# Last cross-attention product of a decoder layer as three rounded products, x loaded into the residual's tile, and a new order of the steps

## The chip, the cores and the metric

The kernel runs on one NeuronCore of a Trainium2 chip. The metric is the device time of one launch in microseconds (us), the median of several runs. TensorE is called PE here, VectorE DVE, ScalarE ACT, GpSimd POOL and SyncE SP, as in the profile.

## The reference

One decoder layer over 32 batches of 224 rows of 512 numbers, all float32. Each of the three parts adds to x:

```python
x = x + self_attention(layernorm(x))                  # 16 heads of 32, times Wff, plus bff
x = x + cross_attention(ctx, layernorm(x))            # one head over 750 rows of context, bv, bo
h = layernorm(x)                                      # router: 2048 keys, the best 8 of each row,
x = x + h + gate * sum(softmax(top8) * values[idx])   # 8 gathered rows of 512, a gate from variance and an MLP
```

The cross attention ends in `probs @ (ctx @ Wv.T + bv) @ Wo.T + bo`. The kernel multiplies the weights out once: `u = probs @ ctx`, and then `u @ m2` with `m2 = Wv.T @ Wo.T`. This last product, 224x512 times 512x512 per batch, is the one that changes.

## The kernel before

**Stages.** The work of a batch is cut into stages that stand for letters: N (statistics of x for the first norm), A (self attention, four groups of four heads), X (cross attention), F (norm and router) and G (sum of the gathered rows). Rows are cut into two tiles of 112 (T = 2, R = 112). All stages run at once on different batches: in round i, stage N works on batch i + 1, A on i, X on i - 1, F on i - 2 and G on i - 3. Rounds 0 to 2 and the last two are written out; the others are a loop on the device. A round before is about 80 us.

**Order.** The tuple ORDER is written out by a planner and holds the steps of one round. Every engine walks through the same tuple and does its own part of each step, in order; between engines only semaphores count. So a step's place in ORDER is its place in the queue of each of the five engines, of SP's transfers and of POOL's too. `("X", "out", 1)` is step `out` of stage X, part 1. LAST is such a list for the time after the last round; there "Z" steps load the sums of the router (`load_agg`), scale them by the gate and add them to `out`.

**PSUM.** A, X and F have 4, 2 and 2 banks. Each product ("fill") takes the next bank of its stage in turn; `wait_free` makes PE wait until the bank's last contents are copied out ("drained").

**Rounded products.** float32 matmuls go through PE as two instructions each. Where `product3` is used, both operands are split into a rounded half `hi` (float32r) and the rest `lo`, and the product is hi·hi + hi·lo + lo·hi, three single instructions. Before, this is done for q, k and v (`qk`, `value`); the router's scores (`f_scores`) use two such products. ACT writes hi, DVE subtracts it to get lo (`lo`, line 820).

**Around the change.** `x_mix` makes u transposed in two parts (two X banks); ACT copies each out (`x_mixed`, line 671) into `uT`, which shares its tile with `xnxT`. `x_out` on PE (line 1191) multiplies with `m2` in float32, one bank for each tile of rows. `x_out` on DVE (line 885) divides by the softmax's sum, adds `x1` and so drains the bank. In the next round `enter` on PE (line 1134) multiplies the self attention's result `oT` by Wff once `("A", "mix", 3)` is drained by ACT; `x_enter` on DVE (line 864) adds `xr`, that is x plus bff, and writes `x1`; `x_norm` makes `xnx` from it, which PE transposes in `("X", "turn", 0)`. x gets into `xr` by an SP load (`next_xr`, line 471, behind step `("X", "enter", 0)`), and bff is added to it by an accumulating transfer of POOL (`bias_x`, line 536, at `("A", "mix", 0)`); both are a round ahead. `bias_x1` adds another bias to `x1` in the same way.

Other transfers on SP's queue: `next_ctx` (line 447) loads 1500 KB of context into `cx` on 125 partitions when the second `x_mix` is done; `spread_moments` (line 459) broadcasts the statistics that `center_lo` on DVE waits for; `store_agg` (line 481) stores the router's sums; `next_xt` (line 465) loads `centered` after `center_lo`.

Of the kernel before, what the change touches and what calls it, by code (L numbers as in the profile page):

```python
# [131 lines left out]
def build(nc, x, ctx, attn_wq_t, attn_wk_t, attn_wv_t, attn_wff_t, attn_bff, x_wk, x_wv, x_bv, x_wq, x_bq,  # L132
# [3 lines left out]
    with stack:  # L136
# [14 lines left out]
        m1, m2 = sb("m1", [P, C * D]), sb("m2", [P, C * D])  # L151
# [27 lines left out]
        xr = sb("xr", [R, T, D])  # L179
# [4 lines left out]
        px = nx[:, :].rearrange("p (t k) -> p t k", t=T)  # L184
        xnxT = sb("xnxT", [P, C, S])
        uT = xnxT
        gT = sb("gT", [P, C, S])
        cx = sb("cx", [P, KC * D])
# [58 lines left out]
        xT_hi, qk_hi, rq_hi = sem("xT_hi"), sem("qk_hi"), sem("rq_hi")  # L247
# [53 lines left out]
        def pipeline(eng, step):  # L301


            def iteration(i):
                batch = {"N": i + 1, "A": i, "X": i - 1, "F": i - 2, "G": i - 3, "W": 0}
                for s, name, arg in with_setup() if isinstance(i, int) and i == 0 else ORDER:
                    b = batch[s]
                    outside = isinstance(b, int) and not 0 <= b < B
                    if (s, name) in step and not outside:
                        step[s, name](b, arg)  # L310
# [33 lines left out]
        staged = [weight(a) for a in (cx, m1, m2)]  # L344
# [5 lines left out]
        bv_rows = uT[:, :, 0:R]  # L350
        m1v, m2v = weight(m1), weight(m2)
# [15 lines left out]
        def halves(w):  # L367
# [3 lines left out]
        late += [xa[:, :, :], va[:, :, :, :].rearrange("p t h d -> p t (h d)"), *halves(wffT), xr[:, :, :]]  # L371
        late += [*halves(weight(m1)), rows_of(big), rows_of(big[:, T * D:]), rows_of(cx), rows_of(cx[:, T * D:]),
                 rows_of(cx[:, 2 * T * D:]), *halves(weight(m2)), x1[:, :, :]]
# [12 lines left out]
        def _(sp):  # L386
# [7 lines left out]
            sp.dma_start(xa[:, :, :], pairs(row(x, 0))).then_inc(x_loaded, 16)  # L394
# [19 lines left out]
            sp.dma_start(xr[:, :, :], tiles(row(x, 0))).then_inc(xr_loaded, 16)  # L414
# [56 lines left out]
            def next_xr(b, _):  # L471
                if isinstance(b, int) and b == B - 1:
# [14 lines left out]
            def load_agg(_, n):  # L487
# [11 lines left out]
                elif k < 17:  # L499
                    wait_drained(sp, "X", FILL["X", "enter", 0] + 1, B - 1)  # L500
                elif k < 19:
                    wait_full(sp, "X", FILL["X", "query", 0] + 1, B - 1)
                elif k < 21:
                    wait_full(sp, "X", FILL["X", "score", 1] + 1, B - 1)
                elif k < 24:
                    wait_full(sp, "X", FILL["X", "mix", 1], B - 1)
                else:
# [7 lines left out]
                          ("N", "spread"): spread_moments, ("N", "center"): next_xt, ("X", "enter"): next_xr,  # L515
# [8 lines left out]
        def _(pool):  # L524
# [11 lines left out]
            def bias_x(b, k):  # L536
                if k == 0:
                    pool.wait_ge(xr_loaded, 16 * (b + 1))
                    apart(pool)
                    pool.dma_start(xr[:, :, :], bff[:, :].unsqueeze(1).to_broadcast([R, T, D]), accum_op=ALU.add)\  # L540
                        .then_inc(xr_biased, 16)
# [40 lines left out]
            pipeline(pool, {("Z", "scale"): add_scaled,  ("A", "mix"): bias_x, ("X", "norm"): bias_x1, ("F", "norm"): add_base,  # L582
# [3 lines left out]
        def _(act):  # L586
# [119 lines left out]

            def log_var(*_):
# [11 lines left out]
            def scale(_, n):  # L719
# [5 lines left out]
                for t in range(T):  # L725
# [5 lines left out]
                           ("W", "split"): split_hi, ("N", "center"): center_hi, ("A", "mix"): mixed,  # L731
# [8 lines left out]
        def _(dve):  # L740
# [47 lines left out]
            def x_moments(b, _):  # L788
                dve.wait_ge(x_loaded, 16 * (b + 1))
# [74 lines left out]
            def x_enter(b, _):  # L864
                dve.wait_ge(xr_biased, 16 * (b + 1))
                for t in range(T):
                    wait_drained(dve, "X", FILL["X", "out", t], b - 1)
                for t in range(T):
# [10 lines left out]
            def x_probs_turned(b, t):  # L879
# [3 lines left out]
                    .then_inc(drained["X"][j % banks["X"]], 1)  # L883

# [103 lines left out]
            def made_m2(_, c):  # L988
                nc.vector.tensor_copy(m2v[:, c, :], made_next()).then_inc(setup_drained, 1)
# [16 lines left out]
            def gates(_, part):  # L1006
                if part == 0:
# [23 lines left out]
                           ("X", "norm"): x_norm, ("X", "score"): x_maxima, ("X", "prob"): x_probs_turned, ("X", "out"): x_out,  # L1031
# [5 lines left out]
        def _(pe):  # L1037
# [153 lines left out]
            def x_out(b, t):  # L1191
                if t == 0:
# [3 lines left out]
                filled("X", job, product(bank("X", job)[0:R, :],  # L1196
                                         [(uT[:, c, t * R:(t + 1) * R], m2v[:, c, :]) for c in range(C)]))
# [129 lines left out]
```

## Time and profile before

| | |
|---|---|
| runs of the kernel before | 2795.46 us median of 3 (2794.47 to 2798.37) |
| profiled execution | 2798.52 us; its span in the trace 2796.7 us, so 1.8 us lie outside the span |
| busy share of the span | PE 94%, DVE 74%, ACT 51%, POOL 25% |
| mean granted clock of TensorE | 0.969 of full speed |

An engine is called busy while an instruction runs; DMA issues and waits are not busy time. The chain of waits is followed backwards from the last instruction to whatever released it. A matmul's shown duration overlaps with the next one; what one of a run costs is read from start to start, or from the length of a piece of the chain.

### The profile page before, as it was taken

To read this page: it belongs to the slowest core of one execution; us is meant where nothing else is said; L and a number is where in the kernel's file an instruction comes from. 1 tells how busy PE (TensorE), PEld (TensorE's weight loads), DVE (VectorE), ACT (ScalarE), POOL (GpSimd) and SP (SyncE) were. 2 spreads that over 40 slices of the span, in tenths; PEclk is the share of its full clock that TensorE was granted. 3 is DMA by queue.
4 is the path that set the end of the run, shared out by engine and by line. 5 is a ranking of instruction groups with operands and counts; after the bars stand their busy time and mean duration, and the time that the engine had idled before them with its cause. 6 is when DMAs were issued, how large, how long until landed. Compare 5 with 4: busy or idle time off the path is not lost.

```text
span 2796.7 us, 55248 instructions
## 1 busy us (share of the span) xinstructions
PE 2628.7 (94%) x18578; PEld 2019.0 (72%) x18578; DVE 2076.5 (74%) x4010; ACT 1429.1 (51%) x4246; POOL 703.7 (25%) x652
## 2 busy tenths in 40 slices
PE   6899999999999999999999999999999999999820
PEld 3578877777788777777887777778877777788610
DVE  3546878777888787778887877788878777877641
ACT  2346545455565454555654545556545555565243
POOL 0001222222222222222222222222222222222345
PEclk8999999999999999999999999999999999999955
DMA  5223454445444544454445444544454445443799
GB/s 176 81 73 78 122 137 105 125 131 135 132 121 122 137 109 121 133 134 131 123 120 137 110 119 134 134 130 125 119 137 113 117 136 134 129 119 106 204 235 177
DMA packets 127779, 360.91 MB, mean 129 GB/s; under 512 B 20721, under 2 KB 25329, under 8 KB 119505
## 3 DMA queue, kind: packets, MB, share of 16 engines
q1 hardware_dynamic: 63730, 198.75, 25.3%
q0 software_dynamic: 64000, 161.52, 24.5%
q8 instruction: 29, 0.48, 0.1%
q14 instruction: 20, 0.16, 0.0%
HBM read 287.70 MB, written 43.15 MB: 118 GB/s over the span
## 4 chain that ended last, share of the span: by engine, by line
PE 92%; DVE 2%; DMA 2%; issue 2%; POOL 1%; ACT 1%; SPq 1%; POOLq 0%; DVEq 0%; ACTq 0%
PE psX L1041 46%; PE psA L1041 19%; PE psF L1041 9%; PE psA L1050 7%; PE psA L1130 4%; PE psA L1107 4%; PE psX L1050 2%; DMA vg<-in_L_ffn_aux_values,idx 1%; PE psF L1050 1%; POOL out L579 1%; POOL vg L562 0%; SPq L391 0%; DMA moments_scratch<-rstd_N 0%; ACT paT L589 0%; DVE top L913 0%
## 5 line engine op out<-in xcount | busy, mean ns | idle before, releaser
L562 POOL DMA_INDIRECT vg<-in_L_ffn_aux_values,idx x512 | 508.3, 993 | 1218.0 <-DVE agg L942 664.5
L626 ACT ACTIVATE pa<-psA,nmax 112x224 f32<-112x224 f32 x1024 | 443.6, 449 | 160.7 <-DVE nmax L844 158.0
L844 DVE TENSOR_REDUCE nmax<-psA 112x4 f32<-112x896 f32 x256 | 267.0, 1085 | 104.4 <-PE psA L1107 104.4
L1041 PE MATMUL psX<-big,gT 128*112 128x375 f32 x1024 | 333.4, 478 | 1.3 <-ACT nx L662 1.0
L942 DVE SCALAR_TENSOR_TENSOR agg<-vg,wt,agg 112x512 f32<-112x512 f32 x420 | 314.6, 749 | 13.7 <-DMA vg<-in_L_ffn_aux_values,idx 0.5
L1041 PE MATMUL psX<-pT,cx 125*128 125x224 f32 x1536 | 307.5, 357 | 0.0
L1041 PEld LDWEIGHTS psX<-pT,cx 125*128 125x128 f32 x1536 | 285.5, 190 | 7.9 <-issue 0.8
L859 DVE TENSOR_TENSOR pa<-pa,rsum 112x896 f32<-112x896 f32 x256 | 279.5, 1092 | 8.8
L589 ACT COPY paT<-psA 112x448 f32<-112x448 f32 x512 | 236.6, 555 | 90.0 <-PE psA L1050 89.8
L1041 PEld LDWEIGHTS psX<-big,gT 128*112 128x112 f32 x1024 | 177.5, 176 | 127.0 <-ACT nx L662 1.2
L610 ACT CAST qk_hi<-psA 128x448 fp32r<-128x448 f32 x128 | 68.3, 534 | 373.7 <-PE psA L1041 373.7
L1041 PE MATMUL psX<-m,xnxT 128*112 128x512 f32 x512 | 233.0, 598 | 0.0
L1041 PE MATMUL psX<-wffT,oT 128*112 128x512 f32 x512 | 225.0, 592 | 0.6 <-ACT oT L589 0.6
L1050 PEld LDWEIGHTS psA<-ident,pa 112*112 112x112 f32 x2048 | 206.0, 135 | 25.8 <-issue 17.8
L1050 PE MATMUL psA<-ident,pa 112*112 112x112 f32 x2048 | 220.7, 261 | 1.8 <-DVE qk_lo L822 0.9
L626 ACT ACTIVATION_READ_ACCUMULATOR pa<-psA,nmax 112x1 f32 x1024 | 212.4, 207 | 0.0
L1041 PE MATMUL psX<-xnxT,m 128*128 128x224 f32 x1024 | 205.3, 359 | 0.6 <-ACT xnxT L589 0.6
L548 POOL DMA_DIRECT2D x<-cb x32 | 38.9, 1217 | 638.1 <-DVE nx L784 638.1
L1041 PEld LDWEIGHTS psX<-xnxT,m 128*128 128x128 f32 x1024 | 193.5, 192 | 5.3 <-ACT xnxT L589 1.0
L1041 PEld LDWEIGHTS psX<-wffT,oT 128*112 128x112 f32 x512 | 90.5, 177 | 129.6 <-issue 129.6
L662 ACT ACTIVATE nx<-psX,xmax 112x375 f32<-112x375 f32 x128 | 72.3, 570 | 197.3 <-DVE xmax L877 196.6
L1041 PEld LDWEIGHTS psX<-m,xnxT 128*112 128x112 f32 x512 | 87.7, 176 | 112.6 <-issue 108.6
(203 smaller groups left out, 5668.8 us busy)
## 6 DMA issues: line engine op xcount, KB each, us to landing
big<-in_ctx_t SPq DMA_DIRECT2D x32, 1500.0 KB, 9.3
cx<-in_ctx SPq DMA_DIRECT2D x32, 1500.0 KB
xa<-in_x SPq DMA_DIRECT2D x32, 448.0 KB, 6.5
centered<-in_x_t SPq DMA_DIRECT2D x32, 448.0 KB, 8.5
xr<-in_x SPq DMA_DIRECT2D x32, 448.0 KB, 3.6
xr<-bff POOLq DMA_DIRECT2D x32, 448.0 KB, 10.6
x<-cb POOLq DMA_DIRECT2D x32, 448.0 KB, 5.9
out<-x SPq DMA_DIRECT2D x32, 448.0 KB, 3.1
```

Of the source, the lines that this page charges most:

```text
L562: pool.indirect_dma_start(vg[:, c % SLOTS, k, :], None, aux_values, bass.IndirectOffsetOnAxis(ap=idx[:, t, n:n + 1], axis=0))\
L589: nc.scalar.copy(dst, src).then_inc(drained[s][j % banks[s]], 1)
L610: nc.scalar.copy(qkT[0][:, k % 2, :], bank("A", j)[:, 0:2 * S]).then_inc(qk_hi, 1)
L626: last = nc.scalar.activation(pa[:, t, h, :], psA[0:R, h, t * S:(t + 1) * S], ACT.Exp, bias=nmax[:, k % 2, h, t:t + 1], accum_out=rsum[:, ...
L662: nc.scalar.activation(px[:, t, j * HK:(j + 1) * HK], bank("X", job)[0:R, 0:HK], ACT.Exp, bias=xmax[:, t:t + 1], accum_out=xsum[:, t, j:j ...
L844: nc.vector.tensor_reduce(nmax[:, k % 2, h:h + 2, :], psA[0:R, h:h + 2, 0:T * S].rearrange("p h (t s) -> p h t s", t=T), AX_X, ALU.max, ne ...
L859: nc.vector.tensor_tensor(pa[:, t, :, :], pa[:, t, :, :], rsum[:, k, t, :].unsqueeze(2).to_broadcast([R, HB, S]), ALU.mult).then_inc(a_sha ...
L942: last = nc.vector.scalar_tensor_tensor(dst, vg[:, c % SLOTS, k, :], w, dst, ALU.mult, ALU.add)
L1041: last = nc.tensor.matmul(dst, stationary, moving, start=n == 0, stop=n == len(pairs) - 1)
L1050: return nc.tensor.transpose(dst, src, ident[0:k, 0:k])
L1107: last = nc.tensor.matmul(psA[0:R, h, t * S:(t + 1) * S], qkT[q][own, k % 2, t * R:(t + 1) * R], qkT[key][own, k % 2, S:2 * S], start=n == ...
L1130: last = nc.tensor.matmul(bank("A", j)[h * DH:(h + 1) * DH, 0:S], va[:, c, HB * k + h, :], paT[:, c, h, :], start=c == 0, stop=c == T - 1)
```

## The change

The last product of the cross attention becomes three float32r products: `uT` and `m2` get a hi and a lo half each, ACT writes uT's hi half into xnxT's tile, and DVE subtracts it into gT's tile (`u_lo`, a new step of DVE at `("X", "mix", part)`); `("X", "out", 0)` on PE now waits for that. m2's halves are made once, in the setup. The tile `xr` is gone: x is loaded straight into `x1`, after the DVE part of `("X", "out", 1)` of the batch before has read it, at a step of its own `("R", "load", 0)`, and biased at `("R", "bias", 0)`; `x_enter` adds in place. The load of x for the statistics is cut into two. The scratch for descriptors of POOL's transfers is half as large. ORDER and LAST are new. In ORDER the two X out steps now stand next to each other, and `("A", "mix", 3)` has no PE step between itself and the next round's `("X", "enter", 0)`.

```diff
 ORDER = (
-    ("X", "enter", 0), ("X", "norm", 0), ("A", "qk", 0), ("G", "sum", 0), ("A", "value", 0), ("X", "turn", 0),
-    ("A", "score", 0), ("F", "norm", 0), ("X", "query", 0), ("A", "share", 0), ("A", "qk", 1), ("A", "qk", 2),
-    ("G", "sum", 1), ("N", "norm", 0), ("F", "turn", 0), ("A", "prob", 0), ("X", "score", 0), ("A", "score", 1),
-    ("G", "sum", 2), ("G", "sum", 3), ("A", "share", 1), ("F", "route", 0), ("X", "score", 1), ("N", "spread", 0),
-    ("A", "mix", 0), ("G", "sum", 4), ("A", "qk", 3), ("X", "prob", 0), ("A", "prob", 1), ("F", "learn", 0),
-    ("X", "prob", 1), ("A", "score", 2), ("X", "mix", 0), ("A", "mix", 1), ("A", "share", 2), ("F", "score", 0),
-    ("A", "prob", 2), ("F", "score", 1), ("G", "sum", 5), ("G", "sum", 6), ("A", "score", 3), ("F", "top", 0),
-    ("X", "mix", 1), ("A", "share", 3), ("A", "mix", 2), ("F", "score", 2), ("X", "out", 0), ("G", "sum", 7),
-    ("A", "prob", 3), ("F", "score", 3), ("A", "mix", 3), ("N", "center", 0), ("X", "out", 1), ("F", "top", 1),
+    ("X", "enter", 0), ("X", "norm", 0), ("A", "qk", 0), ("G", "sum", 0), ("A", "value", 0), ("X", "turn", 0),
+    ("A", "score", 0), ("G", "sum", 1), ("A", "share", 0), ("X", "query", 0), ("F", "norm", 0), ("A", "prob", 0),
+    ("A", "qk", 1), ("G", "sum", 2), ("G", "sum", 3), ("A", "qk", 2), ("F", "turn", 0), ("X", "score", 0),
+    ("A", "score", 1), ("N", "norm", 0), ("F", "route", 0), ("X", "score", 1), ("F", "learn", 0), ("A", "share", 1),
+    ("A", "mix", 0), ("F", "score", 0), ("A", "qk", 3), ("X", "prob", 0), ("G", "sum", 4), ("A", "prob", 1),
+    ("F", "score", 1), ("X", "prob", 1), ("A", "score", 2), ("G", "sum", 5), ("A", "share", 2), ("F", "top", 0),
+    ("X", "mix", 0), ("A", "mix", 1), ("X", "mix", 1), ("G", "sum", 6), ("A", "prob", 2), ("F", "score", 2),
+    ("A", "score", 3), ("N", "spread", 0), ("G", "sum", 7), ("A", "share", 3), ("X", "out", 0), ("X", "out", 1),
+    ("R", "load", 0), ("A", "mix", 2), ("A", "prob", 3), ("R", "bias", 0), ("F", "score", 3), ("A", "mix", 3),
+    ("N", "center", 0), ("F", "top", 1),
 )
...
+        m2 = (sb("m2_hi", [P, C, D], F32R), sb("m2_lo", [P, C, D], F32R))
...
-        uT = xnxT
+        uT = (nc.alloc_sbuf_tensor_at("uT_hi", [P, C, S], F32R, offset=xnxT_at),
+              nc.alloc_sbuf_tensor_at("uT_lo", [P, C, S], F32R, offset=gT_at))
...
-                batch = {"N": i + 1, "A": i, "X": i - 1, "F": i - 2, "G": i - 3, "W": 0}
+                batch = {"N": i + 1, "A": i, "R": i, "X": i - 1, "F": i - 2, "G": i - 3, "W": 0}
...
-                    sp.dma_start(xa[:, :, :], pairs(row(x, b + 1))).then_inc(x_loaded, 16)
+                    for t in range(T):
+                        sp.dma_start(xa[:, t, :], pairs(row(x, b + 1))[:, t, :]).then_inc(x_loaded, 16)
...
             def next_xr(b, _):
-                wait_drained(sp, "X", FILL["X", "enter", 0] + 1, b)
-                sp.dma_start(xr[:, :, :], tiles(row(x, b + 1))).then_inc(xr_loaded, 16)
+                wait_drained(sp, "X", FILL["X", "out", T - 1], b - 1)
+                sp.dma_start(x1[:, :, :], tiles(row(x, b))).then_inc(xr_loaded, 16)
...
-            def bias_x(b, k):
-                if k == 0:
+            def bias_x(b, _):
+                pool.wait_ge(xr_loaded, 16 * (b + 1))
+                apart(pool)
+                pool.dma_start(x1[:, :, :], bff[:, :].unsqueeze(1).to_broadcast([R, T, D]), accum_op=ALU.add)\
+                    .then_inc(xr_biased, 16)
...
             def x_mixed(b, part):
                 j = FILL["X", "mix", part]
-                copy_out("X", j, b, uT[:, 2 * part:2 * part + 2, :], chunks("X", j))
+                wait_full(act, "X", j, b)
+                nc.scalar.copy(uT[0][:, 2 * part:2 * part + 2, :], chunks("X", j)).then_inc(uT_hi, 1)
...
-                    nc.vector.tensor_tensor(x1[:, t, :], bank("X", j)[0:R, :], xr[:, t, :], ALU.add)\
+                    nc.vector.tensor_tensor(x1[:, t, :], bank("X", j)[0:R, :], x1[:, t, :], ALU.add)\
...
+            def u_lo(b, part):
+                j = FILL["X", "mix", part]
+                dve.wait_ge(uT_hi, 2 * b + part + 1)
+                lo(uT[1][:, 2 * part:2 * part + 2, :], bank("X", j)[:, 0:2 * S].rearrange("p (c s) -> p c s", c=2),
+                   uT[0][:, 2 * part:2 * part + 2, :]).then_inc(drained["X"][j % banks["X"]], 1)
...
-                filled("X", job, product(bank("X", job)[0:R, :],
-                                         [(uT[:, c, t * R:(t + 1) * R], m2v[:, c, :]) for c in range(C)]))
+                filled("X", job, product3(bank("X", job)[0:R, :], [(both(uT, ALL, c, slice(t * R, (t + 1) * R)), both(m2, ALL, c, ALL))
+                                                                   for c in range(C)]))
...
-    nc = bacc.Bacc("TRN2", target_bir_lowering=False, num_devices=1, dynamic_dma_scratch_size=8192)
+    nc = bacc.Bacc("TRN2", target_bir_lowering=False, num_devices=1, dynamic_dma_scratch_size=4096)
```

## Rows read from the trace of the kernel before

**Rows 1.** The profile page, 40 equal slices of the span: granted clock of TensorE in tenths.

```profile
PEclk8999999999999999999999999999999999999955
```

**Rows 2.** Stretch by engine: length, busy us (instructions) of each, clock, DMA share, GB/s.

```profile
200.00:280.00 80.00, 79.86 (x578) 61.84 (x577) 47.55 (x101) 42.48 (x129) 9.90 (x7) 1.00 0.34 82
```

**Rows 3.** The chain of waits from 1200 to 1300 us: start, length, what.

```profile
1211.25 0.30 PE psF L1041 x4
...
1212.30 0.81 PE psA L1107 x24
...
1218.74 1.11 PE psF L1041 x4
...
1221.39 0.92 PE psF L1041 x4
...
1229.96 3.44 PE psX L1041 x8
...
1235.86 0.89 PE psA L1130 x16
1236.75 10.48 PE psX L1041 x24
1247.24 8.33 PE psA L1041 x72
...
1291.10 0.30 PE psF L1041 x4
```

**Rows 4.** PE's instructions in order of time: start, length, instruction.

```profile
1229.10 0.39 PE L1041 MATMUL psF<-rkL,rqS 112*112 112x512 f32 x1
...
1229.56 0.40 PE L1041 MATMUL psF<-rkL,rqS 112*112 112x512 f32 x1
```

**Rows 5.** The chain of waits in round 0, at its end.

```profile
125.33 1.01 PE psA L1130 x16
...
126.36 0.35 ACT oT L589
...
126.85 7.09 PE psX L1041 x16
```

**Rows 6.** Transfers by line on the page: KB each, median us from issue to landing.

```profile
xr<-in_x SPq DMA_DIRECT2D x32, 448.0 KB, 3.6
...
x<-cb POOLq DMA_DIRECT2D x32, 448.0 KB, 5.9
```

**Rows 7.** SP's issues in order of time, then a landing of 1236 to 1246 us.

```profile
1227.98 0.28 SPq L451 DMA_DIRECT2D cx<-in_ctx  x1
1235.79 0.36 SPq L485 DMA_DIRECT2D agg_scratch<-agg  x1
...
agg_scratch<-agg SPq DMA_DIRECT2D x1, 224.0 KB, 10.9
```

**Rows 8.** SP's first issue of this load; SP's queue from 112 to 120 us: packets, MB, share.

```profile
109.41 0.28 SPq L439 DMA_DIRECT2D cx<-in_ctx  x1
...
q1 hardware_dynamic: 87, 1.07, 31.3%
```

**Rows 9.** DVE: groups of the page (busy, mean ns), and instructions in order of time.

```profile
L913 DVE MAX8 top<-sc 112x8 f32<-112x2048 f32 x64 | 146.2, 2284 | 3.0 <-ACT sc L589 3.0
...
L896 DVE SCALAR_TENSOR_TENSOR x<-psX,xrec,x 112x512 f32<-112x512 f32 x64 | 48.0, 751 | 66.5 <-PE psX L1041 66.5
...
1218.37 1.09 DVE L859 TENSOR_TENSOR pa<-pa,rsum 112x896 f32<-112x896 f32 x1
...
1247.27 0.69 DVE L871 TENSOR_TENSOR x<-psX,xr 112x512 f32<-112x512 f32 x1 [0.87 <-PE psX L1041]
...
1252.05 1.00 DVE L784 TENSOR_SCALAR nx<-x,mv_X,rstd_X 112x512 f32<-112x512 f32 x2
```

**Rows 10.** DMA queues: POOL's from 141 to 148 us, SP's from 128 to 134 us.

```profile
q0 software_dynamic: 477, 0.92, 86.3%
...
q1 hardware_dynamic: 144, 0.46, 24.2%
```

More of the change, by code:

```diff
@@ L150, in build @@
         wffT = sb("wffT", [P, C, D])
-        m1, m2 = sb("m1", [P, C * D]), sb("m2", [P, C * D])
+        m1 = sb("m1", [P, C * D])
+        m2_at = (nc.sbuf_base + 31) // 32 * 32
+        m2 = (sb("m2_hi", [P, C, D], F32R), sb("m2_lo", [P, C, D], F32R))
+        over_m2 = nc.alloc_sbuf_tensor_at("over_m2", [P, 2 * C, D], F32, offset=m2_at)
         rkS = sb("rkS", [RS, N], F32R)
@@ L177, in build @@
         cxT = big[:, :].rearrange("p (c k) -> p c k", c=C)
-        xr = sb("xr", [R, T, D])
         x1 = sb("x1", [R, T, D])
@@ L184, in build @@
         px = nx[:, :].rearrange("p (t k) -> p t k", t=T)
+        xnxT_at = (nc.sbuf_base + 31) // 32 * 32
         xnxT = sb("xnxT", [P, C, S])
-        uT = xnxT
+        gT_at = (nc.sbuf_base + 31) // 32 * 32
         gT = sb("gT", [P, C, S])
+        uT = (nc.alloc_sbuf_tensor_at("uT_hi", [P, C, S], F32R, offset=xnxT_at),
+              nc.alloc_sbuf_tensor_at("uT_lo", [P, C, S], F32R, offset=gT_at))
         cx = sb("cx", [P, KC * D])
@@ L246, in build @@
         summed, agg_stored = sem("summed"), sem("agg_stored")
-        xT_hi, qk_hi, rq_hi = sem("xT_hi"), sem("qk_hi"), sem("rq_hi")
+        xT_hi, qk_hi, rq_hi, uT_hi, m2_hi = (sem(f"{n}_hi") for n in ("xT", "qk", "rq", "uT", "m2"))
         small_loaded, mask_loaded = sem("small_loaded"), sem("mask_loaded")
@@ L343, in build @@
         xwk, xwv, xwq, woT = (weight(a) for a in (cx, m1, sc, big))
-        staged = [weight(a) for a in (cx, m1, m2)]
+        staged = [weight(cx), weight(m1), over_m2[:, 0:C, :]]
         rk32 = wffT[0:RS, :, :].rearrange("p c d -> p (c d)")
@@ L349, in build @@
         over_d = oT[:, 0, 0:P]
-        bv_rows = uT[:, :, 0:R]
-        m1v, m2v = weight(m1), weight(m2)
+        bv_rows = xnxT[:, :, 0:R]
+        m1v = weight(m1)
         CENTERED = 3
@@ L370, in build @@
         late = [over[0:R, T * n:T * n + T, :] for n in range(12)]
-        late += [xa[:, :, :], va[:, :, :, :].rearrange("p t h d -> p t (h d)"), *halves(wffT), xr[:, :, :]]
+        late += [xa[:, :, :], va[:, :, :, :].rearrange("p t h d -> p t (h d)"), *halves(wffT)]
         late += [*halves(weight(m1)), rows_of(big), rows_of(big[:, T * D:]), rows_of(cx), rows_of(cx[:, T * D:]),
-                 rows_of(cx[:, 2 * T * D:]), *halves(weight(m2)), x1[:, :, :]]
+                 rows_of(cx[:, 2 * T * D:])]
+        late += [over_m2[0:R, T * n:T * n + T, :] for n in range(4)] + [x1[:, :, :]]
         LATE = len(late)
@@ L393, in _ @@
             sp.dma_start(staged[0], rows(attn_wq_t)).then_inc(weight_loaded[0], 16)
-            sp.dma_start(xa[:, :, :], pairs(row(x, 0))).then_inc(x_loaded, 16)
+            for t in range(T):
+                sp.dma_start(xa[:, t, :], pairs(row(x, 0))[:, t, :]).then_inc(x_loaded, 16)
             sp.dma_start(flat(centered), row(x_t, 0)).then_inc(xt_loaded, 16)
@@ L413, in _ @@
             small(gbc[:, :], gate_bias.partition_broadcast(R))
-            sp.dma_start(xr[:, :, :], tiles(row(x, 0))).then_inc(xr_loaded, 16)
+            sp.dma_start(x1[:, :, :], tiles(row(x, 0))).then_inc(xr_loaded, 16)
             def after_split(_, n):
@@ L456, in store_moments @@
                 if not (isinstance(b, int) and b == B - 1):
-                    sp.dma_start(xa[:, :, :], pairs(row(x, b + 1))).then_inc(x_loaded, 16)
+                    for t in range(T):
+                        sp.dma_start(xa[:, t, :], pairs(row(x, b + 1))[:, t, :]).then_inc(x_loaded, 16)
             def spread_moments(b, _):
@@ L471, in next_xr @@
             def next_xr(b, _):
-                if isinstance(b, int) and b == B - 1:
+                if isinstance(b, int) and b == 0:
                     return
-                wait_drained(sp, "X", FILL["X", "enter", 0] + 1, b)
-                sp.dma_start(xr[:, :, :], tiles(row(x, b + 1))).then_inc(xr_loaded, 16)
+                wait_drained(sp, "X", FILL["X", "out", T - 1], b - 1)
+                sp.dma_start(x1[:, :, :], tiles(row(x, b))).then_inc(xr_loaded, 16)
             def store_base(b, _):
@@ L498, in load_agg @@
                     wait_full(sp, "A", FILL["A", "mix", NB - 1], B - 1)
-                elif k < 17:
+                elif k < 16:
                     wait_drained(sp, "X", FILL["X", "enter", 0] + 1, B - 1)
-                elif k < 19:
+                elif k < 18:
                     wait_full(sp, "X", FILL["X", "query", 0] + 1, B - 1)
-                elif k < 21:
+                elif k < 20:
                     wait_full(sp, "X", FILL["X", "score", 1] + 1, B - 1)
-                elif k < 24:
+                elif k < 23:
                     wait_full(sp, "X", FILL["X", "mix", 1], B - 1)
@@ L514, in _ @@
                           ("X", "score"): next_cxT, ("X", "mix"): next_ctx, ("N", "norm"): store_moments,
-                          ("N", "spread"): spread_moments, ("N", "center"): next_xt, ("X", "enter"): next_xr,
+                          ("N", "spread"): spread_moments, ("N", "center"): next_xt, ("R", "load"): next_xr,
                           ("F", "norm"): store_base,
@@ L534, in _ @@
             nc.gpsimd.memset(rqS[:, :].bitcast(F32), 1.0).then_inc(const_ready, 1)
-            def bias_x(b, k):
-                if k == 0:
[L538 to L541, printed above, removed]
+            def bias_x(b, _):
[3 more added lines that the diff above has]
+                    .then_inc(xr_biased, 16)
             def bias_x1(b, _):
@@ L581, in _ @@
             pool.wait_ge(small_loaded, 16 * SMALL)
-            pipeline(pool, {("Z", "scale"): add_scaled,  ("A", "mix"): bias_x, ("X", "norm"): bias_x1, ("F", "norm"): add_base,
+            pipeline(pool, {("Z", "scale"): add_scaled,  ("R", "bias"): bias_x, ("X", "norm"): bias_x1, ("F", "norm"): add_base,
                             ("G", "sum"): next_gather, ("F", "top"): first_gather})
@@ L705, in split_hi, with m2_hi_half @@
                     act.wait_ge(small_loaded, 16 * SMALL)
+            def m2_hi_half(_, c):
+                act.wait_ge(setup_full, ROUTED + c + 1)
+                nc.scalar.copy(m2[0][:, c, :], spare(ROUTED + c)).then_inc(m2_hi, 1)
             def log_var(*_):
@@ L730, in _ @@
             pipeline(act, {("Z", "log"): log_var, ("Z", "gate"): logits, ("Z", "scale"): scale,
-                           ("W", "split"): split_hi, ("N", "center"): center_hi, ("A", "mix"): mixed,
+                           ("W", "split"): split_hi, ("W", "m2"): m2_hi_half, ("N", "center"): center_hi, ("A", "mix"): mixed,
                            ("A", "qk"): qk, ("A", "value"): value, ("A", "score"): exp_scores, ("A", "prob"): probs_turned,
@@ L788, in x_moments @@
             def x_moments(b, _):
-                dve.wait_ge(x_loaded, 16 * (b + 1))
+                dve.wait_ge(x_loaded, 16 * T * (b + 1))
                 statistics("N", b, xa, rstd["N"][:, :])
@@ L866, in x_enter @@
                 for t in range(T):
-                    wait_drained(dve, "X", FILL["X", "out", t], b - 1)
-                for t in range(T):
                     j = FILL["X", "enter", 0] + t
                     wait_full(dve, "X", j, b)
-                    nc.vector.tensor_tensor(x1[:, t, :], bank("X", j)[0:R, :], xr[:, t, :], ALU.add)\
+                    nc.vector.tensor_tensor(x1[:, t, :], bank("X", j)[0:R, :], x1[:, t, :], ALU.add)\
                         .then_inc(drained["X"][j % banks["X"]], 1)
@@ L988, in made_m2 @@
             def made_m2(_, c):
-                nc.vector.tensor_copy(m2v[:, c, :], made_next()).then_inc(setup_drained, 1)
+                dve.wait_ge(m2_hi, c + 1)
+                lo(m2[1][:, c, :], made_next(), m2[0][:, c, :]).then_inc(setup_drained, 1)
             def made_cb(*_):
@@ L1030, in _ @@
                            ("X", "enter"): x_enter,
-                           ("X", "norm"): x_norm, ("X", "score"): x_maxima, ("X", "prob"): x_probs_turned, ("X", "out"): x_out,
+                           ("X", "norm"): x_norm, ("X", "score"): x_maxima, ("X", "prob"): x_probs_turned,
+                           ("X", "mix"): u_lo, ("X", "out"): x_out,
                            ("F", "norm"): f_norm, ("F", "route"): route, ("F", "learn"): learn, ("F", "top"): f_top,
```

49 rows, old and new, of the table LAST are left out of this document.

## Prediction

> **What bounds the kernel now.** I read the stretches of one round's length first: in 80 us PE is busy 79.86 us [rows 2], at full clock in every slice but those at the two ends of the span [rows 1]. The chain of waits in the middle confirms it: from one `learn` to the next, 1211.25 to 1291.10, that is 79.85 us, the chain holds PE pieces and almost nothing else [rows 3]. So a round is as long as PE's work, and every other engine has slack. From about 200 us on this holds for 30 rounds (30 times 79.85 is 2395 us); the setup before and some 190 us behind them, where sums are loaded, scaled and added, are bound by other things. A change here counts 30 times per round: what it takes from PE comes back in full, as long as PE does not begin to wait. That is why I next read the hand-overs that the new order makes short, and the transfers that they hang on.
>
> **The product.** The eight float32 instructions of one X out take 3.44 us [rows 3]; both tiles 6.88. The new form has 12 per tile, 24 in all, each 512 columns wide with 112 stationary columns. The nearest row is the router's scores, the same width in float32r: two instructions lie between 1229.10 and 1229.56, so 0.23 us each [rows 4]. 24 times 0.23 is 5.5, and entering such a run from another kind costs some 0.1: 5.6. Gain 1.3 us per round. The bounds: at the 1.11 us that four of them take when they follow `A mix` [rows 3], 0.28 each, it would be 6.7 and the gain 0.2; without any entry cost it is 1.4. I take 0.23, since 12 stand in a row.
>
> The order changes one more PE cost. A run of four score products takes 1.11 us behind `A mix` and 0.92 behind transposes [rows 3]. Two of the four runs stood behind `A mix` before, one does now: 0.2 gained.
>
> **What the order takes.** Before, `X out 1` stood between `A mix 3` and `X enter`, and covered ACT's copy of `oT`. Now nothing does. Round 0 shows such a place bare: `A mix` starts at 125.33, ACT copies for 0.35 us, `X enter` starts at 126.85 and takes 7.09; together 8.61 us [rows 5]. In full flow the two take 0.89 and 16/24 of 10.48, that is 7.88 [rows 3]. The wait costs 0.7 us per round; below nothing it can't go, as `X enter` needs that copy.
>
> The new DVE work, two subtractions of 448 columns per round, each shorter than the 1.09 us that 896 columns take [rows 9], lies in DVE's slack: 74% of the span over 32 rounds is 65 us of work in 80, and some 1.2 come on top. `u_lo` stands behind `F top 0` in DVE's queue; by the sum of the steps it is done some 2 us before PE gets to `X out 0`, so I cost it at nothing. If that cover went, PE would wait at `X out 0`. I also cost at nothing the second transfer of x for statistics (same bytes, needed a round later), the smaller scratch (in full flow few of POOL's transfers are under way at once), and m2's halves (setup, one time, about 1 us). Three hand-overs (`A qk 1`, `F learn`, `A score 3`) keep margins of about 0.1 to 0.5 us; taken as nothing, at most 0.3 per round together.
>
> **The new wait.** x now gets into `x1` only after `X out 1` is drained, and must be there and biased before `x_enter` of the next round. I count from the end of `A score 3` on PE.
>
> PE: X out 5.6, then `A mix 2` 0.9, `A prob 3` and `F score 3` 2.5 (1233.40 to 1235.86), `A mix 3` 0.9, the wait 0.7, `X enter` 7.0, `qk 0` and `value` 8.3 [rows 3]: PE is ready for `X turn` at 25.9.
>
> DVE: a score's last `share` ended 6.3 us behind its end (1213.11 to 1219.46, [rows 3, 9]); the sum that now lies between fits into DVE's idle time there. Then the reciprocal and two `x_out` of 0.75 [rows 9]: `X out 1` is drained at 8.1. SP issues the load of x at 8.2. In an empty queue it would land 3.6 later [rows 6], but it is not empty: the load of `cx` is issued as `X mix 1` ends, at -3.3. This load runs at 31.3% of the 16 engines, five of them, 1.07 MB in 8 us [rows 8]; 1500 KB then need 11.5 us, with the start about 13, so it ends at about 9.8. What SP issues behind it waits on those five engines: in the kernel before a store of 224 KB, issued 7.8 us behind `cx`, took 10.9 us to land [rows 7]. In the new order `N spread`, `G sum 7`'s store and then x itself stand behind `cx`: I let them take 0.6, 0.9 and 1.5 us there, an estimate from their bytes, and x lands at about 13.2 (lower bound 11.8 without the queue). POOL then issues the bias transfer at 13.7; a like one lands after 5.9 [rows 6]: 19.6. At about the same time `centered` is loaded, as `N center` now ends at 14 (it waits for `spread`, until about 10.9, and has three passes of about 1.1 us [rows 9]). A bias transfer fills all engines for 3 us (86.3% of 7 us for two), the load of `centered` for 1.45 (24.2% of 6 us) [rows 10]; if they share fully, the bias lands up to 1.5 later, 21.1. DVE is free for `x_enter` at 18.8, behind `F top 1` with its two searches of 2.3 us [rows 9], so the transfer decides. From the second `x_enter` to the end of `nx` it is 5.8 us (1247.27 to 1253.05, [rows 9]), with the first 6.4. So `X turn` can start between 26.0 and 27.6, and PE waits 0.1 to 1.7 us; I take 1.1, nearer the upper end, because `centered` is issued within 1 us of the bias.
>
> For this price the Trainium skill has a rule, on the page "DMA: Bandwidth & Descriptors", section "Anatomy of one DMA — SWDGE (gpsimd) path": about 2.0 us fixed plus the bytes at 436 GB/s for a transfer issued from POOL, for 448 KB an estimate of 3.1 us. The row shows 5.9 us for a transfer that adds to what it finds; by the page's figure PE would not wait at `X turn` at all.
>
> **Sum.** Per round -1.3 -0.2 +0.7 +1.1 = +0.3 us; times 30 is +9, with the setup +10. On the profiled execution, 2798.5, that is 2808; this execution is 3 us over the median, so against the median it is 2805 us, 0.35% slower.
>
> **Rivals.**
>
> 1. *No wait at X turn; the change is faster.* The point from which it decides is the bias transfer: if it lands before 19.5, `xnx` is ready when PE arrives, and the round gains 1.3 + 0.2 - 0.7 = 0.8 us. 30 times that is 24: 2772; with a wait up to 0.4, 2784. For it: the bound without contention is only 0.1 us off, and DVE itself would be in time. Against: it needs every link of a chain of six at its lower end, behind `cx`. By the page's price of the transfer it would be this case.
> 2. *The chain is later still.* If `cx` takes as long as in the kernel before (its engines were shared with gathers, and the store behind it landed at 1246.7, so it took up to 18 us), `spread` lands at 15, `N center` ends at 18.5, later than PE reaches `qk 0` (17.5), and `F top 1`, `x_enter` and `xnx` follow: `X turn` at 30. That is 4 us of wait, +3.2 per round, 2890; halfway, 2845. For it: the row of 10.9 us. Against: in the new order no gather is issued while `cx` loads.
> 3. *The three products don't get cheaper.* At 0.28 us an instruction the gain is 0.2; per round -0.2 -0.2 +0.7 +1.1 = +1.4, 2838. For it: entries from other kinds of runs cost that. Against: in the row they follow each other at 0.23.
>
> The clock is no rival: from 70 us on, round 0 with its bare hand-over at 126 us included, the granted clock stands in the top tenth [rows 1, 5].
>
> **How the numbers follow.** What a measurement of this kernel can tell from no change is about 0.2%, 5.6 us, or 0.19 us per round; without the wait at `X turn` a round gains 0.8, so waits of 0.6 to 1.0 us there mean no change. My forecast (a wait of 0.4 to 1.7) has chance 0.52, of which 0.15 is no change, 0.32 slower and 0.05 faster; its own range is 2784 to 2823. Rival 1 has 0.27 (faster), rival 2 0.15 (slower), rival 3 0.06 (slower). Faster 0.32, same 0.15, slower 0.53. The range has to reach to rival 1's 2772 and halfway into rival 2: 2770 to 2845.
>
> **What the profile after would show.** The product: pieces of 24 instructions in 5.5 to 5.7 us for both tiles. The bare hand-over: PE idle about 0.5 us per round ahead of `psX<-wffT,oT`, released by ACT's `oT`. The chain of x: DVE idle ahead of `x<-psX,x`, released by the DMA `x<-bff`, and PE idle of about 1 us per round ahead of the transposes of `nx`; `spread` landing late, so that `centered` on DVE waits about 2 to 3 us. The landing of x would be near 5 us instead of 3.6. What would make it wrong: PE still busy 79.8 of 80 us with no idle time at `X turn` (then rival 1), idle time at `qk 0` (rival 2), or a wait at a hand-over that I cost at nothing, `X out 0` above all.

## The result and the profile after

The changed kernel takes 2977.64 us (median of 8 runs, 2970.22 to 2986.16) against 2797.4 us of the kernel before beside it: a ratio of 1.0645, with 95% interval 1.0628 to 1.0662. That is 180 us more. The forecast was 2805 us, with a range up to 2845: the sign was right, the size far outside. The profiled executions' spans are 2975.9 us and 2796.7 us, 179.2 us apart, and the sums below are made on these.

**Where the 179 us lie.** Once per round SP issues the load of `big`, 31 times from round 1's on; the last two numbers but the count are the first and the last start, 30 rounds apart. Before:

```profile
L445 SPq DMA_DIRECT2D big<-in_ctx_t x31: 346/373/380, 169.5 to 2562.8; - x31
```

After:

```profile
L452 SPq DMA_DIRECT2D big<-in_ctx_t x31: 346/352/1971, 186.2 to 2743.9; - x31
```

A round took (2562.8 - 169.5)/30 = 79.78 us and takes 85.26: 5.48 more, 164.4 us over 30 rounds. Round 1's load comes 16.7 us later, and what follows the last one is 1.9 us shorter. Together 179.2. This way of reading a round's length is used for every run below.

**TensorE now waits.** Its rows in the list of waits of 300 to 2600 us (total, times, longest), where the kernel before had 0.4 us in all:

```profile
PE psA L1059 <- DVE qk_lo L834: 125.3, 27, 5.5
PE psX L1059 <- ACT oT L596: 14.7, 27, 0.6
```

In order of time, in one round (start, length, instruction, and in brackets the idle time before it with what ended it):

```profile
1227.45 0.48 PE L1059 MATMUL psX<-m_hi,uT_hi 128*112 128x512 f32 x1
...
1232.86 0.40 PE L1059 MATMUL psX<-m_hi,uT_lo 128*112 128x512 f32 x1
1238.18 7.12 PE L1059 MATMUL psX<-wffT,oT 128*112 128x512 f32 x16 [0.55 <-ACT oT L596]
1256.81 0.56 PE L1059 MATMUL psA<-wvT_hi,xT_hi 128*112 128x256 f32 x1 [4.67 <-DVE qk_lo L834]
1257.16 0.41 PE L1059 MATMUL psA<-wvT_lo,xT_hi 128*112 128x256 f32 x1
1257.38 0.41 PE L1059 MATMUL psA<-wvT_hi,xT_lo 128*112 128x256 f32 x1
...
1259.51 1.70 PE L1068 MATMUL psX<-ident,nx 112*128 112x112 f32 x8
```

The product is as cheap as forecast: 24 instructions start 0.23 us apart [rows 4] and take from 1227.45 to some 1233.2, 5.7 us where it was 6.88 [rows 3]. The bare hand-over to X enter costs 0.55 us, as round 0 of before showed it [rows 5]. The large wait stands at 1252.14, where no step of the forecast put one: ahead of `value`'s fourth product, for `qk_lo`. `psA` has four banks. qk 0 fills the first of them, `value` fills four, and its fourth is the first one again. So TensorE needs qk 0's bank drained there, and VectorE drains it with `qk_lo`, which its queue holds behind X enter and X norm. In the kernel before this bank came free 0.4 us ahead of need: `qk_lo` ended at 1253.59, and `value`'s fourth product began at 1253.98 (VectorE's and TensorE's instructions there):

```profile
1252.97 0.62 DVE L822 TENSOR_TENSOR qk_lo<-psA,qk_hi 128x448 fp32r<-128x448 f32 x1
...
1253.98 0.28 PE L1041 MATMUL psA<-wvT_hi,xT_hi 128*112 128x256 f32 x1
```

Now VectorE ends it at 1256.76:

```profile
1240.18 1.09 DVE L839 TENSOR_TENSOR centered<-centered,spread 128x896 f32<-128x896 f32 x1 [4.40 <-DMA spread<-moments_scratch]
...
1249.82 1.29 DVE L881 TENSOR_TENSOR x<-psX,x 112x512 f32<-112x512 f32 x2 [1.79 <-DMA x<-bff]
...
1255.22 1.00 DVE L796 TENSOR_SCALAR nx<-x,mv_X,rstd_X 112x512 f32<-112x512 f32 x2
1256.14 0.62 DVE L834 TENSOR_TENSOR qk_lo<-psA,qk_hi 128x448 fp32r<-128x448 f32 x1
```

VectorE comes late twice: it waits 4.40 us for the spread of the moments, and behind that 1.79 us more for the biased x. Before, the second `x_enter` started as TensorE's X enter ended (1247.27 and 1247.24, [rows 3, 9]). Here X enter ends at 1245.30 and the first `x_enter` starts at 1249.82, 4.5 us behind it. The issues of the same round:

```profile
1224.27 0.27 SPq L458 DMA_DIRECT2D cx<-in_ctx  x1
1224.78 0.35 SPq L470 DMA_DIRECT2D spread<-moments_scratch  x1
1231.35 0.34 SPq L493 DMA_DIRECT2D agg_scratch<-agg  x1
1235.95 0.33 SPq L483 DMA_DIRECT2D x<-in_x  x1
1243.39 0.35 SPq L477 DMA_DIRECT2D centered<-in_x_t  x1
...
1242.37 1.21 POOL L547 DMA_DIRECT2D x<-bff  x1 [21.34 <-DMA x<-in_x]
```

and the median landings over the whole run, that answer to [rows 6]:

```profile
x<-in_x SPq DMA_DIRECT2D x32, 448.0 KB, 5.3
x<-bff POOLq DMA_DIRECT2D x32, 448.0 KB, 7.9
spread<-moments_scratch SPq DMA_DIRECT2D x32, 112.0 KB, 14.9
```

**The clock falls in every round.** The two rounds from 1224.5 on, and the stretch behind the wait (columns as in [rows 2]):

```profile
1224.50:1310.50 86.00, 80.78 (x587) 65.44 (x586) 64.67 (x127) 42.95 (x131) 20.88 (x19) 0.96 0.45 117
1310.50:1395.90 85.40, 80.89 (x588) 65.53 (x587) 64.75 (x127) 43.04 (x131) 20.91 (x19) 0.96 0.44 118
...
1256.80:1260.00 3.20, 3.19 (x15) 3.19 (x16) 1.62 (x4) 0.25 (x1) 1.63 (x2) 0.50 0.45 62
```

The granted clock was 1.00 there before [rows 2]. Behind the wait it is 0.50, 1.2 GHz, and `value`'s instructions start 0.21 us apart; in the 20 rounds between 600 and 2300 us it was so each time, for 3 to 6 us. By the granted clock of stretches of 2 us each, a round lost 2.1 us of TensorE's work that way.

**The start.** Ahead of 190 us TensorE waits 9.0 us for round 0's shared probabilities (before: 0.6), by the list of waits, and runs at about half clock around 130 us, where the clock of before was 0.90, by the stretches:

```profile
PE psA L1068 <- DVE pa L871: 9.0, 4, 6.1
```

```profile
120.00:140.00 20.00, 12.96 (x111) 9.34 (x111) 8.24 (x12) 8.94 (x28) 0.00 (x0) 0.54 0.23 83
```

### The profile page after: what moved, and what is told of

The parts are those of the page before. It is cut to its first block and busy times, and to the rows that moved or that the text cites. A ratio compares the mean times of both kernels' runs of the same rounds, so it can differ in the third digit from the quotient of the medians.

```text
span 2975.9 us, 56026 instructions
## 1 busy us (share of the span) xinstructions
PE 2651.0 (89%) x18834; PEld 2119.4 (71%) x18834; DVE 2101.0 (71%) x4074; ACT 1431.0 (48%) x4250; POOL 708.3 (24%) x652
## 5 line engine op out<-in xcount | busy, mean ns | idle before, releaser
L569 POOL DMA_INDIRECT vg<-in_L_ffn_aux_values,idx x512 | 514.4, 1005 | 952.8 <-DVE agg L958 749.1
L1059 PEld LDWEIGHTS psX<-pT,cx 125*128 125x128 f32 x1536 | 285.5, 190 | 15.3 <-issue 11.9
L1059 PE MATMUL psA<-wvT_hi,xT_hi 128*112 128x256 f32 x512 | 159.7, 312 | 136.5 <-DVE qk_lo L834 136.5
L547 POOL DMA_DIRECT2D x<-bff x32 | 38.6, 1206 | 744.3 <-DMA x<-in_x 744.3
L1059 PEld LDWEIGHTS psA<-wvT_hi,xT_hi 128*112 128x112 f32 x512 | 100.9, 197 | 143.2 <-DVE qk_lo L834 143.2
L596 ACT COPY va<-psA 112x256 f32<-112x256 f32 x128 | 47.7, 372 | 300.5 <-PE psA L1059 300.5
```

The costliest lines, as they stand in the source:

```text
L547: pool.dma_start(x1[:, :, :], bff[:, :].unsqueeze(1).to_broadcast([R, T, D]), accum_op=ALU.add)\
L569: pool.indirect_dma_start(vg[:, c % SLOTS, k, :], None, aux_values, bass.IndirectOffsetOnAxis(ap=idx[:, t, n:n + 1], axis=0))\
L596: nc.scalar.copy(dst, src).then_inc(drained[s][j % banks[s]], 1)
L1059: last = nc.tensor.matmul(dst, stationary, moving, start=n == 0, stop=n == len(pairs) - 1)
```

## The experiments

Each kernel is the changed one with the edit named. Times are medians; the ratio is to the kernel before on the same chip.

**1. qk 0 and A score 0 ahead (order alone).**

```diff
-("X","enter",0), ("X","norm",0), ("A","qk",0), ("G","sum",0), ("A","value",0), ("X","turn",0), ("A","score",0),
+("A","qk",0), ("X","enter",0), ("X","norm",0), ("G","sum",0), ("A","value",0), ("A","score",0), ("X","turn",0),
```

> The changed kernel, with one difference, in the order alone: qk 0 ahead of X enter, and A score 0 ahead of X turn. x is loaded and biased as late as in the changed kernel. Theory (bank): the 180 us are TensorE's wait of 4.67 us a round for VectorE's qk_lo, which stands behind X norm and so behind the late x, and half speed for some 5 us after it. With qk_lo ahead of X enter no fill of value waits, and A score 0 (some 4 us) covers what is left of X norm: wait under 0.5 us a round, TensorE's clock as before the change, 2755 to 2790 us. Rival (late x): the late x costs by itself wherever X norm stands, so the wait only moves to X turn, 3 us or more of it, 2880 us or more. Rival (order): the rest of the new order costs too, 2800 to 2880 us with no wait of over 1 us in one place.

Measured: 3258.36 us, ratio 1.1657 (1.1637 to 1.1676), a round of 94.14 us. The time lies in the open range of the second, but its wait at X turn did not appear, so none of the three came out. The wait for `qk_lo` is gone, as the theory has it, but two others of its size are there:

```profile
PE psA L1059 <- DVE xT_lo L834: 136.2, 25, 6.0
PE psX L1059 <- ACT xnxT L596: 131.7, 24, 5.5
```

X enter's 7.1 us had covered qk 0's wait for the late `xT_lo`; now nothing does. And X query stood behind A score 0, which had covered ScalarE's copy of X turn; now the copy stands behind A score 0's exponentials:

```profile
1287.88 0.47 ACT L633 ACTIVATE pa<-psA,nmax 112x224 f32<-112x224 f32 x1
...
1288.30 0.99 ACT L596 COPY xnxT<-psX 128x448 f32<-128x448 f32 x2
```

**2 to 4. x early, the spread early, both.** x goes to the tile of X's probabilities, which is free from X prob 1 on, and is biased there; its load stands behind X prob 1 and its bias behind the sixth sum, and `x_enter` reads it from that tile. The spread goes ahead of `cx`'s load on SP's queue.

```diff
-wait_drained(sp, "X", FILL["X", "out", T - 1], b - 1)
-sp.dma_start(x1[:, :, :], tiles(row(x, b)))
+wait_full(sp, "X", FILL["X", "prob", 1] + 1, b - 1)
+sp.dma_start(xnx, tiles(row(x, b)))
...
-("X","prob",0), ("G","sum",4), ... ("A","score",3), ("N","spread",0),
+("X","prob",0), ("N","spread",0), ("G","sum",4), ... ("A","score",3),
```

x early alone:

> The changed kernel, but x is loaded into the tile of X's probabilities as soon as X prob 1 has read them, and biased there; order otherwise the same, so the spread stays behind cx's load. Theory (bank, two late chains): VectorE's x_enter no longer waits for the bias, but now for VectorE itself, whose product with the spread waits 4.40 us and ends F top 1 at 1248.0 where x_enter started at 1249.8; so the wait for qk_lo falls only by 1.8 us, from 4.67 to about 2.9 us a round: 2865 to 2925 us. Rival (late x alone): the chain of x is the only late one, the wait goes wholly: 2755 to 2790 us.

The spread early alone:

> The changed kernel, but the spread of the moments stands on the queue right after X prob 0, ahead of cx's load, and x is loaded and biased as in the changed kernel. Theory (bank, two late chains): VectorE's wait of 4.40 us for the spread goes, but x_enter still waits for the bias: the wait for qk_lo stays 3.7 to 4.7 us a round, 2940 to 2980 us. Rival (the spread alone is the cause): 2755 to 2790 us.

Both:

> Both of the edits above: x early in the tile of X's probabilities and the spread ahead of cx's load; order otherwise that of the changed kernel, qk_lo still behind X norm. Theory (bank, two late chains): X norm ends at about 1251 on the changed kernel's time, qk_lo by 1251.7, ahead of TensorE's 1252.1 at value's fourth fill; no wait, TensorE's clock back, X enter's 0.55 us of waiting for oT stays: 79.85 - 1.3 - 0.2 + 0.55 = 78.9 us a round, 2755 to 2785 us. Rival (order): something else in the new order costs, over 2800 us.

Measured: neither 2977.64; x early 3007.37 (ratio 1.0759, 1.0741 to 1.0778); the spread early 2885.16 (1.0328, 1.0306 to 1.0351); both 2779.06, ratio 0.994 (0.9918 to 0.9961), 0.6% faster than before. The effects don't add: +30, -92, and together -199. Only with both does TensorE cease to wait in the rounds, except for `oT`, and its clock is back (the stretch, then the first row of the list of waits; its other two are one wait each, of 5.8 and 0.6 us, behind 2540 us):

```profile
300.00:2600.00 2300.00, 2277.93 (x16957) 1840.24 (x16956) 1880.40 (x3666) 1242.38 (x3773) 627.18 (x554) 1.00 0.47 126
```

```profile
PE psX L1061 <- ACT oT L596: 15.6, 29, 0.5
```

A round is 78.76 us there, 1.02 less than before; the forecast without its wait at X turn said 0.8. So both chains ahead of `qk_lo` are late, and the theory holds for neither and for both. Its two middle values missed. With x early, the chain through the spread got longer: the spread lands after 18.3 us, not 14.9. The bias transfer is now issued 3.2 us ahead of `cx`'s load; that the two share engines, and that this makes the spread late, is argued, not shown. VectorE waits 7.3 us a round for it, and TensorE for `qk_lo` and `xT_lo`:

```profile
DVE centered L839 <- DMA spread<-moments_scratch: 197.9, 27, 7.7
...
PE psA L1061 <- DVE qk_lo L834: 116.1, 27, 4.3
PE psA L1061 <- DVE xT_lo L834: 30.3, 27, 1.5
```

With the spread early, x and its bias land sooner too (4.1 and 6.9 us for 5.3 and 7.9), so that the wait falls to 2.6 us where 3.7 was the least expected:

```profile
PE psA L1059 <- DVE qk_lo L834: 73.2, 28, 3.8
```

**5. qk 0 between X enter and X norm.**

```diff
-("X","enter",0), ("X","norm",0), ("A","qk",0),
+("X","enter",0), ("A","qk",0), ("X","norm",0),
```

> The changed kernel with one step moved: qk 0 stands between X enter and X norm, so VectorE does qk_lo right behind x_enter and X norm after it; x, bias and spread are as late as in the changed kernel. Theory (late chain, first deadline at the bank): value's fourth fill no longer waits, but x's norm comes 0.6 us later than it did and TensorE meets it at X turn, about 1.4 us of work further on: the wait moves there with 3 to 4 us, 2920 to 2965 us. Rival (the bank alone): without the bank's wait nothing else is late, 2770 to 2800 us.

Measured: 2950.6 us, ratio 1.0555 (1.0539 to 1.0572), a round of 84.30 us, as the theory has it. The wait moved to X turn, 3.0 us a round:

```profile
PE psX L1068 <- DVE nx L796: 80.5, 27, 3.2
```

So the bank is only the first place that meets the late x; X turn, where the forecast had put the wait, is the next.

**6. `cx` in two transfers.**

```diff
-sp.dma_start(cxv, row(ctx, b + 1)...)
+for at in (slice(0, 112), slice(112, KP)):
+    sp.dma_start(cxv[at], row(ctx, b + 1)...[at])
```

> The changed kernel, with cx's load as two transfers, of 112 and of 13 partitions, in place of one of 125, so that its packets go to all engines of the queue; order, x and bias as in the changed kernel. Theory (five engines hold the queue): the spread lands 4 us earlier or more, VectorE's wait for it goes, x lands in about 4 us in place of 5.3, and the run is like the one with the spread alone ahead of cx: 2860 to 2900 us. Rival (queue order, whatever the engines): the spread still stands behind 1500 KB and lands as late, 2950 to 2985 us. Rival (x too): the whole chain comes early enough, 2770 to 2800 us.

Measured: 2874.22 us, ratio 1.0296 (1.0278 to 1.0315), inside the theory's range; TensorE still waits 2.2 us a round for `qk_lo`. Both loads behind `cx` land sooner:

```profile
x<-in_x SPq DMA_DIRECT2D x32, 448.0 KB, 3.5
...
spread<-moments_scratch SPq DMA_DIRECT2D x32, 112.0 KB, 8.2
```

That 125 partitions load on five engines [rows 8] is what the Trainium skill says on the page "DMA: Bandwidth & Descriptors", section "Why a DMA increments its semaphore by 16 and not by 1": the engines used are the largest number up to 16 that divides the slowest dimension on both sides, 5 for 125 and 16 for 112. The trace agrees: in this run SP's queue kept 88.6% of the 16 engines busy from 1264 to 1268 us, with `cx` and the spread behind it under way, where `cx` in one transfer had kept 31.3% busy [rows 8].

**7. The order of before.** x early, the three products, and before's order, its spread already ahead of `cx`.

> Three rounded products, statistics in two transfers, x early in the tile of X's probabilities, and the order of the kernel before (with the load and the bias of x put in behind X prob 1 and the sixth sum). Theory (the new order earns nothing): the round is that of before less the product's 1.3 us, 78.5 us, without X enter's 0.55 us of waiting and without the some 16 us that the new order costs ahead of the first round; m2's halves cost up to 6 us there: 2753 to 2766 us. Rival (the new order is worth something in the rounds): 2775 us or more.

Measured: 2826.91 us, ratio 1.0118 (1.0102 to 1.0133); the theory fell and the rival holds. Round 1 starts 11 us earlier than in the new order, but a round is 80.60 us:

```profile
L451 SPq DMA_DIRECT2D big<-in_ctx_t x31: 346/351/367, 174.4 to 2592.3; - x31
```

The list of waits of 300 to 2600 us has two rows:

```profile
PE psA L1069 <- DVE pa L870: 23.0, 56, 0.5
PE psX L1060 <- DVE uT_lo L833: 20.4, 28, 0.7
```

VectorE's `u_lo` stands too close ahead of X out there. The other wait is for a share of VectorE's; that `u_lo`, queued among them, delays it is argued. Together they are 1.55 us a round, and with the product's 1.3 make 80.03; 0.57 us of the round are not explained. So with the old order the three products did not pay (80.60 us a round against 79.78 before), and with the new one and both chains early they did (78.76).

**8. One float32 product again,** in the version with both early.

```diff
-product3(bank("X", job)[0:R, :], [(both(uT, ...), both(m2, ...)) for c in range(C)])
+product(bank("X", job)[0:R, :], [(uT[:, c, t * R:(t + 1) * R], m2[0][:, c, :]) for c in range(C)])
```

> The version with x early and the spread early, in the new order, with one part undone: the last cross-attention product is one float32 product again (u and m2 in one piece, no u_lo). Theory (the product earns 1.2 to 1.4 us a round): 36 to 42 us slower than that version's 2779 us, less up to 6 us of setup: 2810 to 2821 us. Rival (the products earn nothing): 2770 to 2785 us.

Measured: 2817.96 us, ratio 1.0085 (1.0071 to 1.0099), as expected.

```profile
L451 SPq DMA_DIRECT2D big<-in_ctx_t x31: 347/352/2197, 181.8 to 2583.7; - x31
```

A round of 80.06 against 78.76: the product earns 1.30 us, the forecast's term. Round 1's load comes at 181.8 for 185.8: m2's halves cost 4 us once.

**9 and 10. F score 3 behind A mix 3; then the setup too,** in the version with both early.

```diff
-("F","score",3), ("A","mix",3),
+("A","mix",3), ("F","score",3),
...
-2: (("W","m2",1), ("W","m2",2), ("W","m2",3), ("W","router",0)),
+3: (("W","m2",1), ("W","m2",2), ("W","m2",3), ("W","router",0)),
```

The score alone:

> The version with x early and the spread early, with one step moved: F score 3 stands behind A mix 3, between it and X enter. Theory (bare hand-over): ScalarE's copy of oT (0.55 us on TensorE's path) is then covered by the score's products, and each round loses that wait: 16 us under that version's 2779, 2758 to 2768 us. Rival (the wait comes back elsewhere, at F top 1 on VectorE and so at qk_lo): 2775 to 2800 us.

With the setup's move:

> The same, and in round 0 the setup steps of m2's last three parts and of the router's keys stand behind A share 0 in place of ahead of it, so that VectorE shares before it splits them. Theory (the new order's 12 us ahead of the rounds are round 0 without cover: TensorE waits 6.1 us there for pa, and 3 us more in smaller waits): 4 to 9 us under the run without this move, 2750 to 2763 us. Rival (the setup is bound by its loads): no change within 3 us.

Measured: 2806.23 us, ratio 1.004 (1.0027 to 1.0053), and 2794.4, ratio 0.9992 (0.9984 to 1.0001). The score's move lost 27 us where it should have won 16. F score 3 had covered ScalarE's copy of `paT`, a longer wait than that of `oT`, and VectorE's `qk_lo` comes too late as well; that F top 1 behind the later score is the reason is argued:

```profile
PE psA L1150 <- ACT paT L596: 21.6, 28, 0.8
PE psA L1061 <- DVE qk_lo L834: 12.6, 29, 0.4
```

The setup's move brought 12 us by the medians. In the two profiled executions round 1's load comes 4.7 us earlier, but the spans differ by 0.5 us alone, as the stretch behind the last load is longer; so the 12 us are not accounted for.

**11. The setup's move alone,** in the version with both early.

> The version with x early and the spread early, in its own order (F score 3 ahead of A mix 3), and the setup's move alone: m2's last three parts and the router's keys behind A share 0. Theory (round 0 without cover): the first load of context for round 1 is issued 4 to 5 us earlier, as it was with the same move beside the other order, and the run is 5 to 12 us under 2779: 2766 to 2775 us. Rival (that gain came from the other order): 2777 us or more.

Measured: 2769.66 us, ratio 0.9909 (0.9892 to 0.9925): 0.9% faster than the kernel before, the best of all.

```profile
L452 SPq DMA_DIRECT2D big<-in_ctx_t x31: 347/352/1623, 177.6 to 2540.2; - x31
```

## Why the prediction was wrong

**The product, right.** Forecast 1.3 us a round, measured 1.30 with it alone undone. Rival 3 is out.

**The bare hand-over, right in its place.** 0.7 us forecast, 0.54 measured.

**The new wait, wrong in its place and its size.** The forecast let TensorE run "`qk 0` and `value` 8.3" and be ready for X turn at 25.9, counted from A score 3's end, and met `xnx` there with 1.1 us of wait. That counts only the work, not whom `value`'s banks wait for; the trace of before held that deadline, with 0.4 us to spare. Put on the same count (A score 3 ends at about 1227.4), the profile says:

- TensorE stops at 24.7, at `value`'s fourth product, 1.2 us ahead of 25.9.
- The chain of x ends later than summed: the spread lands at 12.7 (10.9 forecast), x at 14.3 (13.2), the bias at 22.3 (21.1 at most), `nx` ends at 28.8. The forecast took 27.0, so it is 1.8 us later, of the 3 us to rival 2's 30. (Two sums in that chain don't come out as written: 9.8 and the three terms behind it make 12.8 for x, not 13.2, and 21.1 + 6.4 makes 27.5.) The spread's landing of 15.3 us and VectorE's 4.40 us of waiting for it are rival 2's mechanism, though at `qk 0` TensorE didn't wait.
- `qk_lo` itself comes behind `nx`, 0.6 us.

1.1 + 1.2 + 1.8 + 0.6 = 4.7, the 4.67 of the profile. Experiment 5 separates these: with `qk_lo` out of the way the wait is 3.0 us at X turn, so even a right place would have left the forecast short by 1.9 us (0.6 of them `qk_lo`, which stands ahead of the norm there). Rival 1's "DVE itself would be in time" is out as well: with x early but the spread late, VectorE was not.

What the transfers cost one another was summed too small. `cx` on more engines alone brings the spread and x back to 8.2 and 3.5 us (experiment 6). The bias landed after 7.9 us, with the load of `centered` issued 1 us behind it, and after 6.0 where it is issued earlier in the round (experiments 2 and 4). The estimate of 3.1 us that the forecast drew from the Trainium skill (page "DMA: Bandwidth & Descriptors", section "Anatomy of one DMA — SWDGE (gpsimd) path") stays far below both.

**"The clock is no rival", wrong.** The reason given was that from 70 us on, round 0 included, the granted clock stands in the top tenth. That is a mean over a slice of 70 us, and the slice with round 0 hides a fall (TensorE's instructions of the kernel before):

```profile
120.16 1.72 PE L1130 MATMUL psA<-paT,va 112*32 112x224 f32 x16 [4.62 <-ACT pa L626]
...
125.33 0.96 PE L1130 MATMUL psA<-paT,va 112*32 112x224 f32 x16 [0.67 <-ACT paT L589]
```

In a wait of 4.62 us the granted clock, 1.00 from 115 to 117 us, fell to 0.50; it was 0.52 from 120.2 to 124.3 us, and the same 16 instructions took 1.72 us for 0.96; behind the bare hand-over at 126 us, with 0.56 us of wait, the clock was full (1.00 from 124.3 to 130 us). In the new kernel, with waits of 3.9 to 5.5 us, the clock fell in each of the 20 rounds looked at. By the rounds' lengths it costs 5.48 - (4.64 + 0.54 - 1.30 - 0.2) = 1.8 us, of which the 0.2 (the score's runs) is the forecast's own, not measured by itself. That is 54 us of the 179. Rival 2 reckoned with 4 us of wait and still stopped at 2890 us, as neither the clock nor the next term is in it.

**"m2's halves (setup, one time, about 1 us)" and an order that costs nothing ahead of the rounds, wrong.** 16.7 us are lost there: 4 for the halves (experiment 8), some 11 for the order (experiment 7 against the version with both early), of which a change of the setup's place gave back 8.2 (185.8 to 177.6).

**`u_lo` at nothing, right in the new order.** No wait for it stands among TensorE's rows there. Experiment 7 shows what it costs when its cover is gone: a wait of 0.73 us ahead of X out (20.4 over 28), where the forecast had said that it would be. The other terms put at nothing (the second transfer for the statistics, the smaller scratch) were not measured by themselves.

What stays open: why the spread came 3.4 us later when x was early, the 0.57 us of experiment 7, and the 12 us of experiment 10; no run took these apart.

## What to carry to other kernels

A late chain is priced at the first thing that waits for it, and that may be a bank that an unrelated instruction behind it on the same engine has to drain: for each step that gets later, list what its engine's queue holds behind it, and which fill needs each of those drains. A wait of some microseconds on TensorE can cost more than its length, as here half-speed work followed it; and a mean over a long slice hides such a stretch. Undo late chains together: with two of them ahead of one deadline, curing one showed +30 and -92 us, and both -199.

## What the runs showed of the hardware

The half-speed stretch behind a wait is no smooth function of the wait's length. With the spread early alone, a round with 3.04 us of wait went on at full clock, and another with 3.15 us did not; of the 20 rounds looked at 9 fell to half speed, the shortest behind 1.88 us. The six microseconds behind these two waits (the clock is the third number from the right):

```profile
976.39:982.39 6.00, 6.00 (x59) 5.74 (x60) 4.24 (x7) 2.81 (x10) 3.18 (x3) 1.00 0.67 116
1222.69:1228.69 6.00, 6.00 (x51) 5.52 (x52) 2.87 (x6) 1.57 (x4) 3.17 (x3) 0.72 0.67 117
```

In experiment 5, with waits of 2.35 to 3.22 us at another place of the round, it fell in 19 of 20. So about the same wait is cheap in one round and dear in another. Over a run the loss still adds up to what the rounds' lengths say: in experiment 3, 0.82 us a round by the clock of 20 rounds, and 0.79 by the length (82.16 less the 78.76 of both early, less the wait of 2.61).
